# A ternary gated FFN inside a graph network: row scales taken out of the weights and applied to the sums of two PSUM banks

## What was changed

Stage b quantizes gate and up weights to -1, 0, 1, and multiplies only the odd input blocks, by the ratio of the odd block's scale to the even block's. Even blocks then have no low part; odd blocks keep one. In stage c gate and up are each summed in two banks: bank e holds input blocks 2e and 2e+1, with five matmuls in place of six. One bank of each is read by ScalarE (times its row scale, into SBUF), the other by VectorE (times its row scale, plus the first). The second up bank is the first gate bank, used again. The graph stage's index tile moves from PSUM to SBUF to free a bank.

```diff
-        wgu = [sb(ffn, f"wgu_{n}", [P, 2 * FB, DK, P], F32R) for n in ("hi", "lo")]
+        wgu_hi = sb(ffn, "wgu_hi", [P, 2 * FB, DK, P], F32R)
+        wgu_lo = sb(ffn, "wgu_lo", [P, 2 * FB, DK // 2, P], F32R)
+        wscale = sb(ffn, "wscale", [P, 2 * FB, DK // 2], F32)
...
-                    nc.vector.tensor_tensor(q[0], q[0], bc(scale.unsqueeze(2), full), ALU.mult).then_inc(done, 1)
...
+                    own.step(nc.vector.tensor_copy(wscale[:, at, :], even))
+                    own.step(nc.vector.reciprocal(sc[:, 1, 0:DK // 2], even))
+                    own.step(nc.vector.tensor_mul(sc[:, 2, 0:DK // 2], odd, sc[:, 1, 0:DK // 2]))
+                    odd_blocks = wq[:, j].rearrange("p (e b) c -> p e b c", b=2)[:, :, 1, :]
+                    nc.vector.tensor_tensor(odd_blocks, odd_blocks, bc(sc[:, 2, 0:DK // 2].unsqueeze(2), (P, DK // 2, P)),
+                                            ALU.mult).then_inc(s["wq"], 1)
...
-            pG = pb(ctx, "pG", [P, 4 * P], F32)
-            pU = pb(ctx, "pU", [P, 4 * P], F32)
+            pG = [pb(ctx, f"pGc{e}", [P, 4 * P], F32) for e in range(2)]
+            pU = [pb(ctx, "pU0", [P, 4 * P], F32), pG[0]]
...
-            tiota = pb(ctx, "tiles_c", [P, 512], F32)[:, 0:P]
+            tiota = sb(ctx, "tiles_c", [P, P], F32)[:]
+            gate_sum = sb(ctx, "gate_sum", [P, 4 * P], F32)
+            up_sum = sb(ctx, "up_sum", [P, 4 * P], F32)
...
# TensorE
+                    a, b = 2 * e, 2 * e + 1
+                    terms = ((hi[:, a, :], x_hi[:, a, :]), (hi[:, a, :], x_lo[:, a, :]), (hi[:, b, :], x_hi[:, b, :]),
+                             (hi[:, b, :], x_lo[:, b, :]), (lo[:, e, :], x_hi[:, b, :]))
...
-                    wait_alone(pe, s["silu"], steps_before(i, g, f) + 1, s["fence_pe"])
-                    hidden(pG, i, g, f, 0).then_inc(s["gate_ps"], 1)
+                    wait_alone(pe, s["up_b"], step + 1, s["fence_pe"])
+                    hidden(pG[0], g, f, 0, 0).then_inc(s["gate_ps"], 1)
+                    wait_alone(pe, s["gate_b"], step + 1, s["fence_pe"])
+                    hidden(pG[1], g, f, 0, 1).then_inc(s["gate_ps"], 1)
...
-                    wait_alone(pe, s["hmul"], steps_before(i, g, f) + 1, s["fence_pe"])
-                    hidden(pU, i, g, f, 1).then_inc(s["up_ps"], 1)
+                    wait_alone(pe, s["up_a"], step + 1, s["fence_pe"])
+                    hidden(pU[0], g, f, 1, 0).then_inc(s["up_ps"], 1)
+                    wait_alone(pe, s["gate_a"], step + 1, s["fence_pe"])
+                    hidden(pU[1], g, f, 1, 1).then_inc(s["up_ps"], 1)
...
# ScalarE, gate
+                    act.wait_ge(s["silu"], step + 1)
+                    act.wait_ge(s["gate_ps"], 2 * step + 1)
+                    nc.scalar.activation(gate_sum[:, 0:n], pG[0][:, 0:n], ACT.Identity, scale=wscale[:, f, 0:1]).then_inc(s["gate_a"], 1)
                     act.wait_ge(s["h_lo"], step + 1)
-                    act.wait_ge(s["gate_ps"], step + 1)
-                    nc.scalar.activation(sil[:, 0:n], pG[:, 0:n], ACT.Silu).then_inc(s["silu"], 1)
+                    act.wait_ge(s["gate_b"], step + 2)
+                    nc.scalar.activation(sil[:, 0:n], gate_sum[:, 0:n], ACT.Silu).then_inc(s["silu"], 1)
...
# ScalarE, up
+                    act.wait_ge(s["hmul"], step + 1)
+                    act.wait_ge(s["up_ps"], 2 * step + 2)
+                    nc.scalar.activation(up_sum[:, 0:n], pU[1][:, 0:n], ACT.Identity, scale=wscale[:, FB + f, 1:2]).then_inc(s["up_b"], 1)
...
# VectorE
+                def gate(i, g, f):
+                    step, n = steps_before(i, g, f), len(GROUPS[g]) * P
+                    dve.wait_ge(s["gate_ps"], 2 * step + 2)
+                    dve.wait_ge(s["gate_a"], step + 1)
+                    nc.vector.scalar_tensor_tensor(gate_sum[:, 0:n], pG[1][:, 0:n], wscale[:, f, 1:2], gate_sum[:, 0:n],
+                                                   ALU.mult, ALU.add).then_inc(s["gate_b"], 1)
...
+                    dve.wait_ge(s["up_b"], step + 2)
+                    nc.vector.scalar_tensor_tensor(up_sum[:, 0:n], pU[0][:, 0:n], wscale[:, FB + f, 0:1], up_sum[:, 0:n],
+                                                   ALU.mult, ALU.add).then_inc(s["up_a"], 1)
+                    dve.wait_ge(s["up_a"], step + 2)
                     dve.wait_ge(s["silu"], step + 2)
-                    dve.wait_ge(s["up_ps"], step + 1)
-                    nc.vector.tensor_tensor(sil[:, 0:n], pU[:, 0:n], sil[:, 0:n], ALU.mult).then_inc(s["hmul"], 1)
+                    nc.vector.tensor_tensor(sil[:, 0:n], up_sum[:, 0:n], sil[:, 0:n], ALU.mult).then_inc(s["hmul"], 1)
```

More of the change, by code:

```diff
@@ L863, in _, with quantize @@
                 own = Steps(dve, s["dve"])
-                def quantize(w, q, n, done):
+                def quantize(w, q, n):
                     full = (P, n, P)
@@ L875, in quantize @@
                     own.step(nc.vector.tensor_tensor(q[0], q[0], q[1], ALU.subtract))
-                    nc.vector.tensor_tensor(q[0], q[0], bc(scale.unsqueeze(2), full), ALU.mult).then_inc(done, 1)
                 def wide(q):
-                    j = q % 2
+                    j, at = q % 2, q // 2 + q % 2 * FB
                     dve.wait_ge(w_in[j], (q // 2 + 1) * 16)
-                    quantize(wraw[:, j], [wq[:, j], under_q[:, 0:DK]], DK, s["wq"])
+                    quantize(wraw[:, j], [wq[:, j], under_q[:, 0:DK]], DK)
+                    even, odd = (sc[:, 0, 0:DK].rearrange("p (e b) -> p e b", b=2)[:, :, b] for b in range(2))
+                    own.step(nc.vector.tensor_copy(wscale[:, at, :], even))
[4 more added lines that the diff above has]
+                                            ALU.mult).then_inc(s["wq"], 1)
                     dve.wait_ge(s["wq"], q + 1)
@@ L886, in wide_rest @@
                     dve.wait_ge(s["hi"], q + 1)
-                    nc.vector.tensor_tensor(wgu[1][:, at].rearrange("p a c -> p (a c)"), pW[:, j].rearrange("p a c -> p (a c)"),
-                                            wgu[0][:, at].rearrange("p a c -> p (a c)").bitcast(F32), ALU.subtract).then_inc(s["lo_done"], 1)
+                    nc.vector.tensor_tensor(wgu_lo[:, at], pW[:, j].rearrange("p (e b) c -> p e b c", b=2)[:, :, 1, :],
+                                            wgu_hi[:, at].rearrange("p (e b) c -> p e b c", b=2)[:, :, 1, :].bitcast(F32),
+                                            ALU.subtract).then_inc(s["lo_done"], 1)
                 def down(i):
                     dve.wait_ge(wd_in, (i + 1) * 16)
-                    quantize(wdraw[:], [wdq[:], under_q[:]], FB, s["d_wq"])
+                    quantize(wdraw[:], [wdq[:], under_q[:]], FB)
+                    nc.vector.tensor_tensor(wdq[:], wdq[:], bc(sc[:, 0, 0:FB].unsqueeze(2), (P, FB, P)), ALU.mult).then_inc(s["d_wq"], 1)
                     dve.wait_ge(s["d_wq"], i + 1)
@@ L1055, in wide @@
                     act.wait_ge(s["ps"], q + 1)
-                    nc.scalar.copy(wgu[0][:, q // 2 + q % 2 * FB].rearrange("p a c -> p (a c)"),
+                    nc.scalar.copy(wgu_hi[:, q // 2 + q % 2 * FB].rearrange("p a c -> p (a c)"),
                                    pW[:, q % 2].rearrange("p a c -> p (a c)")).then_inc(s["hi"], 1)
@@ L1165, in program @@
             "tail small_in nv_clear msg fence fence_sp fence_pe fence_dve onehot used split agg own_rows aggT conv relu "
-            "x1 var std rs xn xT_ps xT_hi xT_lo gate_ps up_ps silu hmul h_hi h_lo down x2 var2 std2 rs2 "
+            "x1 var std rs xn xT_ps xT_hi xT_lo gate_ps up_ps gate_a gate_b up_a up_b silu hmul h_hi h_lo down x2 var2 std2 rs2 "
             "xn2 row_hi row_lo dve".split())}
@@ L1277, in _ @@
             def _(pe):
-                for n in ("used", "silu", "hmul", "xT_lo"):
+                for n in ("used", "silu", "hmul", "xT_lo", "gate_b", "up_a", "up_b"):
                     pe.sem_inc(s[n], 1)
@@ L1311, in turn, with hidden @@
                     last.then_inc(s["xT_ps"], 1)
-                def hidden(ps, i, g, f, which):
-                    hi, lo = (w[:, which * FB + f] for w in wgu)
+                def hidden(ps, g, f, which, e):
+                    hi, lo = wgu_hi[:, which * FB + f], wgu_lo[:, which * FB + f]
                     x_hi, x_lo = xT[g][:, 0], xT[g][:, 1]
                     n = len(GROUPS[g]) * P
-                    terms = [(w, v, c) for c in range(DK) for w, v in ((hi, x_hi), (hi, x_lo), (lo, x_hi))]
-                    for m, (w, v, c) in enumerate(terms):
-                        last = nc.tensor.matmul(ps[:, 0:n], w[:, c, :], v[:, c, :], start=(m == 0), stop=(m == len(terms) - 1))
+                    a, b = 2 * e, 2 * e + 1
+                    terms = ((hi[:, a, :], x_hi[:, a, :]), (hi[:, a, :], x_lo[:, a, :]), (hi[:, b, :], x_hi[:, b, :]),
+                             (hi[:, b, :], x_lo[:, b, :]), (lo[:, e, :], x_hi[:, b, :]))
+                    for m, (w, v) in enumerate(terms):
```

(17 more changed lines are left out.)

## The program it belongs to

```python
def _quantize_weight(w, group_size):
    o, i = w.shape
    wg = w.reshape(o, i // group_size, group_size)
    scale = jnp.mean(jnp.abs(wg), axis=-1, keepdims=True) + EPS
    wq = jnp.clip(jnp.round(wg / scale), -1.0, 1.0) * scale
    return wq.reshape(o, i)
...
x = x + _L0_gnn_ref(_layernorm(x, axis=-1), ...)     # 100000 edges
gate = _bitlinear(x, w_gate)                         # x: layernorm of the rows, 512 -> 1408
up = _bitlinear(x, w_up)                             # 512 -> 1408
h = jax.nn.silu(gate) * up
x = x + _bitlinear(h, w_down)                        # 1408 -> 512
```

## The kernel as it stood

| what | value |
| --- | --- |
| time, median of 3 runs | 5504.4 us (5498.14 to 5507.36) |
| profiled execution: its own time | 5501.49 us |
| profiled execution: span | 5499.8 us |
| TensorE busy (matmul) | 3040.2 us, 55% |
| VectorE busy | 1943.0 us, 35% |
| ScalarE busy | 1054.2 us, 19% |
| mean granted TensorE clock | 0.746 |
| first and last start of a gate matmul | 1738.3 and 3708.4 us |
| gate matmuls with the high weights | 1232, mean 385 ns |
| from 3000 to 3100 us: TensorE, VectorE, ScalarE busy | 94.83, 43.42, 28.30 us |
| ScalarE cast of `pair`, from 2600 to 3500 us | 35, mean 619 ns |

### One profiled run, no edit

How to read it: one execution, slowest core, us unless ns; L and a number is a source line. 1 busy time by engine, 2 the same in 40 slices (tenths; PEclk the granted TensorE clock), 3 DMA queues, 4 the chain that set the end, 5 groups by cost and what they waited for, 6 DMA issues and landing times. The chain is left out here.

```text
span 5499.8 us, 57642 instructions
## 1 busy us (share of the span) xinstructions
PE 3040.2 (55%) x16329; PEld 2096.9 (38%) x16330; DVE 1943.0 (35%) x3572; ACT 1054.2 (19%) x1689; POOL 2164.8 (39%) x2187
## 2 busy tenths in 40 slices
PE   7311115542001111139999999994666676676789
PEld 7300005541000000018777877881222233222367
DVE  9300007898001000005445444523223233232366
ACT  3100004540000000003233323321011111111244
POOL 0577760000777777750000000005555455554244
PEclk9555557875555555559999999996888788788789
DMA  3111101210100000012223222325555555555455
GB/s 101 25 9 9 8 8 43 72 36 17 11 3 3 3 7 7 3 17 92 95 83 99 85 89 88 102 89 160 170 170 159 171 163 167 173 164 158 138 183 155
DMA packets 237098, 458.28 MB, mean 83 GB/s; under 512 B 80956, under 2 KB 102700, under 8 KB 236866
## 3 DMA queue, kind: packets, MB, share of 16 engines
q0 software_dynamic: 112384, 235.97, 17.0%
q1 hardware_dynamic: 124482, 219.41, 12.6%
HBM read 388.49 MB, written 73.25 MB: 84 GB/s over the span
## 5 line engine op out<-in xcount | busy, mean ns | idle before, releaser
L1725 POOL DMA_INDIRECT rows<-xn_rows,srcT x784 | 743.9, 949 | 679.1 <-DVEq L2188 453.1
L120 POOL DMA_INDIRECT msg_c<-hid_rows,srcT x784 | 812.3, 1036 | 259.4 <-issue 245.8
L1874 PE MATMUL pV<-rows,oh 128*128 x2240 | 656.4, 439 | 358.0 <-issue 334.7
L120 POOL DMA_INDIRECT msg_b<-hid_rows,srcT x464 | 474.4, 1023 | 148.9 <-issue 146.2
L1874 PEld LDWEIGHTS pV<-rows,oh 128*128 x2240 | 240.2, 108 | 759.2 <-issue 615.3
L1109 PE MATMUL pG<-parts,los 128*128 128x200 bf16 x1920 | 255.8, 289 | 488.0 <-issue 464.3
L1708 POOL IOTA bases<- 128x49 f32 x1 | 0.2, 183 | 1302.3 <-POOLq L339 1302.3
L1344 PE MATMUL acc<-wd,hT 128*128 128x512 f32 x1617 | 433.9, 411 | 131.1 <-issue 129.0
L1319 PE MATMUL pG<-xT,wgu_hi 128*128 128x512 f32 (+1 forms) x1232 | 376.0, 385 | 124.7 <-issue 102.2
L1319 PE MATMUL pU<-xT,wgu_hi 128*128 128x512 f32 (+1 forms) x1232 | 375.6, 385 | 121.1 <-issue 85.1
L1109 PEld LDWEIGHTS pG<-parts,los 128*128 128x128 bf16 x1920 | 200.4, 113 | 536.2 <-issue 494.8
(11 more groups left out here) (383 smaller groups left out, 4634.0 us busy)
## 6 DMA issues: line engine op xcount, KB each, us to landing
wd<-wd_rows SPq DMA_DIRECT2D x154, 512.0 KB
we<-in_L_ffn_expert_w SPq DMA_DIRECT2D x16, 1024.0 KB
msg_c<-hid_rows,srcT POOLq DMA_INDIRECT x784
x_rows<-xr SPq DMA_DIRECT2D x49, 256.0 KB, 3.7
xn_rows<-pair SPq DMA_DIRECT2D x49, 256.0 KB
rows<-xn_rows,srcT POOLq DMA_INDIRECT x784
res<-x_rows SPq DMA_DIRECT2D x49, 256.0 KB
x_rows<-agg SPq DMA_DIRECT2D x49, 256.0 KB
```

The costliest lines, as they stand in the source:

```text
L120: nc.gpsimd.indirect_dma_start(msg[:, c, :], None, table, bass.IndirectOffsetOnAxis(ap=srcT[:, c:c + 1], axis=0)).then_inc(landed[u % 2], 16)
L1725: nc.gpsimd.indirect_dma_start(rows[:, u % RING, c, :], None, xn2_rows, bass.IndirectOffsetOnAxis(ap=srcT[:, u * Q + c:u * Q + c + 1], axi ...
L1874: last = nc.tensor.matmul(pV[:, ds(to, 1), :].rearrange("p a d -> p (a d)"), oh[:, ds(to, 1), c, :].rearrange("p a d -> p (a d)"), rows[:, ...
```

## Expected

TensorE was taken to limit stage c on average from 2450 to 3712 us, VectorE the first steps of a group. Net +75 us over 6.5 passes and about +10 us of half-pace matmuls gave 5585 us, range 5460 to 5680 us.

## On the chip

Change in run time: +2.3%.

The changed kernel takes 5630.3 us (median of 8 runs, 5611.98 to 5644.73) against 5502.9 us for the kernel before, timed beside it: 127 us more, a ratio of 1.023 with a 95% interval of 1.0213 to 1.0248. The profiled execution took 5635.16 us, its span is 5633.4 us. The forecast was 5585 us, 5460 to 5680 us, and slower with a chance of 0.72.

The account below looks back on a forecast made before the run.

Parts of the forecast that it names:

- VectorE is the limit in the first steps of a group: Stage c behind the gather: VectorE works 8.17 us a step without a pause; the change makes it 11.7 us.
- The chain of VectorE, Silu, scaling, cast and VectorE: Stage c: Silu waits for VectorE's gate sum, scaling and cast stand behind it, VectorE waits about 2.3 us.
- A 384-column group loses 14 us in steps 0 to 4 and gets 4 back: Stage c, 384-column group: +14 us over steps 0 to 4, the six others give back 4.
- The give-back: Time regained in a group's later steps from fewer matmuls: 4 us with 384 columns, 6.5 us with 512.
- A 512-column group loses 8 us and gets 6.5 back: Stage c, 512-column group: loses about 8 us and gets 6.5 back.
- Together +11 to 12 us a pass: Stage c behind the gather: net loss of both group widths, over 6.5 passes +75 us.
- nothing changed in that stretch: Stage c before 2450 us, steps of roughly 100 us beside the gather: nothing depends on matmuls, no change expected.
- About 115 us gained if TensorE stays the limit: Stage c, 2450 to 3712 us: four fewer matmuls save 0.82 us a step over roughly 143 steps.
- More time at half clock, about +10 us: TensorE runs matmuls at half pace for some us behind a 2.17 us stall; more stalls add about 10 us.
- without a pause: VectorE in a group's first steps: busy throughout 8.17 us a step on `rows`, product, low part and one-hot build.

Follow-up runs that it names:

- the gain alone: The kernel before with the four low-by-high matmuls a step of input blocks 0 and 2 left out, nothing added: 5433.0 us, ratio 0.9886.

## Looking back

### Why the prediction had the direction and the main mechanism right, and the size too small

The forecast was 5585 us, some 82 us more than before; 127 us more were measured. The main cause: in the first four or five of the eleven steps of a group the change takes matmuls from TensorE where VectorE sets the pace, and gives VectorE and ScalarE more to do there. Against the kernel before (5496.3 us beside the experiments), leaving out the same four matmuls a step, with nothing added, took 5433.0 us, a gain of 63 us. The full change took 5630.3 us, in a comparison in which the kernel before took 5502.9 us. Without VectorE's two sums it took 5475.5 us: these two operations, with the chain that hangs on them, cost 155 us.

- *VectorE is the limit in the first steps of a group, and such a step would grow from 8.17 to about 11.7 us, by 0.6 + 0.6 us of operations and about 2.3 us of waiting.* Right. VectorE's timeline shows 11.31 us, with 0.62 and 0.61 us of new operations and a wait of 1.94 us. With Silu moved on ScalarE behind the scaling and cast of the finished rows, and behind the up scaling, the wait vanished, the step took 9.28 us and the kernel 5560.5 us: that order alone is 70 us. In the changed kernel without VectorE's two sums the step took 8.04 us. A new operation of VectorE costs about its own time there (1.1 us of the step for 1.23 us of operations), and a new dependence that stops work done ahead on another engine costs more (2.0 us).
- *The chain of VectorE, Silu, scaling, cast and VectorE.* Right, and visible in ScalarE's order: idle 6.99 us until VectorE's gate sum, and only then Silu, scaling (0.80 us) and cast (0.62 us), of which the last two need nothing of the gate.
- *A 384-column group loses 14 us in steps 0 to 4 and gets 4 back in the six others.* The loss was 12.1 us. The give-back is the term that failed: the other steps took 1.0 us more than before, 53.7 for 52.7 us. Taking the matmuls away with nothing added would have given 3.3 us (49.4 us), as forecast or nearly. VectorE's sums cost 2.7 us (53.7 against 51.0 us without them) and the rest of the change 1.6 us, together more than the gain. How they do so is argued and not shown. In 1000 us of the stretch, over groups of both widths, TensorE waits 21.2 us for VectorE's low part of the transposed rows (3.5 us before, but already 9.9 us with the four matmuls left out and nothing added), 10.0 us for the low part of the product (before not at all) and 8.0 us for rows that ScalarE normalizes (before not at all). All of this stands behind added operations in the order of its engine, so I take these waits to be how the gain was lost. Against it speaks that with Silu moved the first wait fell to 12.1 us and these steps still took 53.7 us.
- *A 512-column group loses 8 us and gets 6.5 back.* The loss was mis-sized: 10.4 us. The prediction gives no working for its 8 us. With four matmuls fewer and nothing added the first four steps take 30.2 us, before 30.0 us, so VectorE sets them already in the kernel before, as it does in the narrower group. The give-back was 5.8 us.
- *Together +11 to 12 us a pass (one group of each width), +75 us.* It was +17.7 us a pass, 115 us over 6.5 passes, of 127 measured. Of the 6.2 us a pass that the forecast missed, 5.0 us are the give-back of the narrower group. Of the rest of the time I can name no cause: the first gate matmul started at 1754 us in the changed kernel's trace and at 1738 us before, but at 1729 to 1744 us in three kernels with the same stage b, so that this can be scatter of single executions. From there to the first `residual` behind the gather both traces take 770 us, so nothing changed in that stretch, as forecast.
- *About 115 us gained if TensorE stays the limit.* It never could be: 63 us were there to gain, since the four matmuls are worth nothing in four or five of eleven steps. Putting four matmuls back into the changed kernel showed the same from the other side: 51 us more, none of it in the first steps.
- *More time at half clock, about +10 us.* The granted clock in 1000 us of the stretch fell from 0.98 to 0.92, so there was more of it. The 10 us had no working, and the price was not isolated. It did not set the outcome: the kernel with six matmuls had 0.96 and was 51 us slower than the changed one, and that with Silu moved had about the same clock (0.93) and was 70 us faster.

The prediction also has VectorE work "without a pause" in a step of a group's first half. That is a misreading: in the kernel before, of the 8.17 us, VectorE stood idle 0.65 us for ScalarE's cast of the product and 1.09 us ahead of its own cast of the messages:

```profile
2719.98 0.24 DVE L162 CAST mstage<-msg_c 128x160 bf16 x1 [1.09 <-issue]
```

That VectorE's order sets the step all the same is shown by the 8.10 us that it took with four matmuls fewer.

What was left aside: 42 us lie between the change without VectorE's sums and the gain alone. A pass differs by 2.9 us, or 19 us in all. There TensorE waits for ScalarE's copy out of the bank that gate and up share (29.3 us in 1000 us). Whether a bank of its own for the second up sum would remove that was not tried. The other 23 us are not explained; in the two traces the first gate matmul starts 14 us apart, before any of this work.

The Trainium skill, "Perfetto Trace Analysis", section "Optimization Strategy", says that some kernels have several regimes, in which the most contended engine changes over time. This case's traces agree: with four matmuls fewer and nothing added, the first steps of a 384-column group took 38.4 us as before, and the others 49.4 us for 52.7 us. The mean over 1000 us of the kernel before hides it, with TensorE busy 95% and VectorE 48%. The Trainium skill, "VectorE: DVE Perf Modes", section "The TRN2 errata — SBUF-src ops pay a fixed extra latency per instruction", puts an fp32 `tensor_tensor` of 512 columns at 691 ns. The trace of the kernel before agrees, with a median of 692 ns for that of `pair` (fp32 in, fp16 out); the fused multiply and add of two tensors, which the change adds, measured more, up to 752 ns.

### What to carry to other kernels

Before work is moved from one engine to another, find which engine sets each step, not the stretch: where the order of the receiving engine sets the step, as here in four or five of eleven, the removed work is worth nothing and every added operation is paid nearly in full. And look in the order of a third engine at what stands behind an operation that now has to wait: here 70 us came from work that needed nothing of it. The cheapest way to see both is to run the removal alone, which gave 63 us, and then the full change.

### What the runs showed of the hardware

VectorE's fused multiply and add takes longer than its plain operation of two tensors, even when both read PSUM: in the changed kernel the operations on `gate_sum` (min, median, max ns of 77 each of 512 and 384 columns) took

```profile
L1514 DVE SCALAR_TENSOR_TENSOR gate_sum<-pGc,wscale,gate_sum x154: 616/682/752, 1781.1 to 3836.4; 128x512 f32<-128x512 f32 x77, 128x384 f32<-128x384 f32 x77
```

and the plain ones that multiply by up, in the kernel before, took

```profile
L1488 DVE TENSOR_TENSOR sil<-pU,sil x154: 547/620/693, 1804.0 to 3711.2; 128x512 f32<-128x512 f32 x77, 128x384 f32<-128x384 f32 x77
```

That is some 60 to 70 ns more, 616 for 547 ns and 752 for 693 ns at the ends, and over 154 steps some 9 us of busy time for each of the two added operations. I had put the added operations at "0.56 us or more" by the plain one.
